# Cross-attention block: the first sweep's chunks of a step are issued only between its scores and its products with V

### What is the reference?

```python
# B=8 batches, S=256 queries, 1601 keys, D=128, 16 heads of 8, fp32
q = split_heads(layernorm(x) @ Wq + bq)
k = split_heads(ctx @ Wk + bk)
v = split_heads(ctx @ Wv + bv)
scores = einsum('bhqd,bhkd->bhqk', q, k) / sqrt(8) + mask
attn = softmax(scores, axis=-1)
y = merge(einsum('bhqk,bhkd->bhqd', attn, v)) @ Wo + bo
x = x + tanh(g_xattn) * y
x = x + tanh(g_ffn) * ffn(layernorm(x))     # 8-bit weights, LoRA, gelu
```

### Which lines change?

The chunks of both half steps of a step are given out by its first half, and the second half gets none. Number and order of the chunks stay the same, and VectorE's program takes them in the same order. By the formula a unit's 13 steps had, between scores and products, 1,1,0,0,1,1,1,0,1,1,1,0,0 chunks, and behind the products 0,1,1,1,0,0,1,1,0,0,1,1,1; after the change they have 1,2,1,1,1,1,2,1,1,1,2,1,1 and none.

```diff
         def chunks_ahead(half):
 
             def pos(n):
                 return CHUNKS * (n + 2 * LEAD) // (2 * KT)
-            return range(pos(half), pos(half + 1))
+
+            return range(pos(half), pos(half + 2)) if half % 2 == 0 else range(0)
```

### What does the profiler show before the change?

How to read it: one execution, slowest core, us unless ns; L and a number is a source line. 1 busy time by engine, 2 the same in 40 slices (tenths; PEclk the granted TensorE clock), 3 DMA queues, 4 the chain that set the end, 5 groups by cost and what they waited for, 6 DMA issues and landing times.

```text
span 770.6 us, 17412 instructions
## 1 busy us (share of the span) xinstructions
PE 643.6 (84%) x6821; PEld 276.3 (36%) x6821; DVE 623.0 (81%) x729; ACT 557.7 (72%) x1120; POOL 230.7 (30%) x357
## 2 busy tenths in 40 slices
PE   0454584536999999999999999999999999998998
PEld 0243463401333333333333333333333333332477
DVE  5898297558899989989998998999999899995232
ACT  0354374501798988888888898888888889888553
POOL 2982053031232323223323222432322252242100
PEclk9978688755999999999999999999999999999899
DMA  7115996983034223223422323332233223200001
GB/s 247 43 57 154 328 276 179 264 199 74 3 72 100 45 44 87 45 58 68 92 45 45 88 51 59 64 89 44 45 88 61 60 54 87 45 2 2 1 14 43
DMA packets 74569, 66.05 MB, mean 86 GB/s; under 512 B 9052, under 2 KB 63364, under 8 KB 74487
## 3 DMA queue, kind: packets, MB, share of 16 engines
q1 hardware_dynamic: 72822, 64.80, 34.6%
q10 hardware_dynamic: 1664, 0.12, 0.1%
HBM read 43.79 MB, written 20.79 MB: 84 GB/s over the span
## 4 chain that ended last, share of the span: by engine, by line
PE 60%; DVE 13%; ACT 12%; issue 5%; DMA 4%; SPq 3%; POOL 2%; ACTq 0%; POOLq 0%; DVEq 0%
PE ps L1184 24%; PE ps L1166 16%; PE ps L1116 12%; ACT pt L748 11%; DVE mx_part L874 3%; DMA k_scr<-k_pool 3%; DVE v_op L845 2%; PE ps L1224 2%; PE ps L1237 2%; SPq L380 1%; DVE k_pool L847 1%; DMA x_all<-in_x 1%; PE ps L1141 1%; PE ps L1206 1%; DMA v_scr<-v_op 1%
## 5 line engine op out<-in xcount | busy, mean ns | idle before, releaser
L874 DVE TENSOR_REDUCE mx_part<-ps 128x2 f32<-128x800 f32 (+1 forms) x512 | 484.6, 988 | 55.3 <-PE ps L1116 53.8
L748 ACT ACTIVATE pt<-ps 128x512 f32<-128x512 f32 (+1 forms) x832 | 451.9, 596 | 80.7 <-PE ps L1166 61.4
L1184 PE MATMUL ps<-pt,v_op 128*32 128x256 f32 (+1 forms) x3328 | 268.5, 394 | 7.8 <-issue 7.8
L1116 PE MATMUL ps<-k_op,q_ops 54*128 54x400 bf16 (+1 forms) x1024 | 178.8, 346 | 27.6 <-POOL work L543 16.9
L1166 PE MATMUL ps<-q_ops,k_op 54*128 54x256 bf16 (+1 forms) x1664 | 164.4, 276 | 11.6 <-ACT pt L748 5.3
L1184 PEld LDWEIGHTS ps<-pt,v_op 128*32 128x32 f32 (+1 forms) x3328 | 66.7, 108 | 104.2 <-issue 62.3
L1116 PEld LDWEIGHTS ps<-k_op,q_ops 54*128 54x128 bf16 x1024 | 49.7, 94 | 143.2 <-issue 79.3
L1166 PEld LDWEIGHTS ps<-q_ops,k_op 54*128 54x128 bf16 (+1 forms) x1664 | 55.3, 96 | 121.0 <-ACT pt L748 116.4
L557 POOL CAST mx_bf<-mx_t 8x128 bf16<-8x128 f32 x32 | 9.1, 284 | 258.3 <-ACT mx_t L713 258.3
L1063 PE MATMUL ps<-work,w_qkv 128*128 128x512 f32 (+1 forms) x64 | 32.7, 596 | 43.2 <-ACT work L670 31.9
L579 POOL TENSOR_TENSOR o_inv<-work,one_neg 128x8 f32<-128x8 f32 x32 | 52.7, 1646 | 22.3 <-ACT work L728 22.3
(11 more groups left out here) (158 smaller groups left out, 515.8 us busy)
## 6 DMA issues: line engine op xcount, KB each, us to landing
k_scr<-k_pool SPq DMA_DIRECT2D x24, 400.2 KB, 5.9
k_op<-k_scr SPq DMA_DIRECT2D x64, 150.1 KB
k_op<-k_scr SPq DMA_DIRECT2D x64, 100.1 KB
work<-in_ctx SPq DMA_DIRECT2D x8, 768.0 KB
v_scr<-v_op SPq DMA_DIRECT2D x8, 768.0 KB
q_ops<-q_scr SPq DMA_DIRECT2D x128, 48.0 KB
v_in<-v_scr SPq DMA_DIRECT2D x8, 768.0 KB
k_op<-k_scr SPq DMA_DIRECT2D x64, 50.0 KB
```

Source lines behind the costliest of these rows:

```text
L748: act.activation(pt[0:r, slot, hb * BANK:(hb + 1) * BANK], bank(step_bank(g, t, hb))[0:r, :], ACT.Exp).then_inc(exp_done, 1)
L874: nc.vector.tensor_reduce(mx_part[:, g % 2, :, pr, qt, n], ps[:, 2 * (c % 2):2 * (c % 2) + 2, 0:hi - lo], AX.X, ALU.max).then_inc(s1_done, 1)
L1116: m = nc.tensor.matmul(outs[hb], q1_op[half(hb, 0, KR), slot, pr, qt * P:(qt + 1) * P], kv_k[half(hb, 0, KR), slot, pr, lo:hi], start=(arm ...
L1184: m = nc.tensor.matmul(bank(PV_BANK)[32 * h:32 * h + 32, 0:S], v_op[0:r, g, t, h, :], pt[0:r, (KT * g + t) % 4, (h % 2) * BANK + (h // 2) ...
```

### What were the times without the change?

| what | value |
|---|---|
| median of 3 runs | 771.15 us (766.52 to 771.64) |
| the profiled execution | 772.43 us, span 770.6 us |
| PE busy | 643.6 us (84%) |
| DVE busy | 623.0 us (81%) |
| ACT busy | 557.7 us (72%) |
| 450 to 500 us: PE, DVE, ACT busy | 48.13, 46.05, 44.43 us of 50 |
| granted TensorE clock there | 1.00 of full speed |

### What did the forecast say?

No engine alone was taken to limit the attention stage: ScalarE and TensorE form a chain, VectorE has little slack. Per unit 0.5 us lost less 0.38 returned, +0.12 times 32 units, about +4 us, gave 775 us, range 763 to 789.

### Did it help?

The edit cost 1.9% of the run time.

| | before | after |
|---|---|---|
| median | 770.91 us (766.52 to 771.64, 4 runs) | 783.91 us (783.36 to 787.0, 4 runs) |
| ratio | | 1.0188, 95% interval 1.0148 to 1.0227 |
| profiled execution: time, span | 772.43, 770.6 us | 787.0, 785.2 us |
| first to last turned maxima (31 units) | 178.2 to 699.5: 521.3 us | 176.1 to 712.2: 536.1 us |

The change made the kernel 13.0 us slower. The forecast was 775 us. The traces put the whole loss between the first and the last turned maxima, in the attention stage: 14.8 us there, against 14.6 us of span between these two profiled executions. The granted TensorE clock from 200 to 650 us was 1.00 of full speed in both, so the clock is no part of the loss there.

What follows compares the result with a forecast made beforehand.

Steps and rivals of the forecast that it cites:

- the second chunk of a pair waits for VectorE and holds up products and next scores: Attention steps with two chunks ahead of the products: steps 6 and 10 together lose about 0.4 us per unit.
- step 1 loses 0.1: Attention step 1, two chunks ahead of the products, VectorE ahead there: a loss of 0.1 us per unit.
- 0.38 us per unit comes back: Attention steps with no chunk left before the next scores: 0.3 us where maxima are turned, 0.08 or so in other single steps.
- The sum: Attention stage: 0.5 us lost minus 0.38 returned, net +0.12 us per unit, times 32 units about +4 us.
- the likeliest of the three outcomes: Whole kernel: within 1% at chance 0.48, against 0.15 for faster and 0.37 for slower by over 1%.
- The strongest way to the other side: Attention stage: second chunk seldom finds VectorE late, only the 0.38 us per unit stays as gain: 12 us, 759 us.

### Why the prediction had the right direction and the wrong size

The cause: TensorE works in order. A chunk (a part of the next unit's first sweep, two matmuls into one of two pairs of PSUM banks) may start only when VectorE has reduced the chunk before last, and after the change that wait stands ahead of the products with V. Before, such a chunk stood behind them, and the products filled the time. Three steps of a unit's 13 became longer, step 2 by 0.21, step 6 by 0.11, step 10 by 0.16 us, 0.48 of the 0.51 us by which a unit of the attention stage grew (16.70 to 17.21 us). Of the 31 stretches between turned maxima the 29 inner ones grew by 0.51 us each, 14.8 us in the two traces, and the two at the ends cancel out; the medians differ by 13.0 us (770.9 to 783.9). What shows the cause: with VectorE's reductions halved (0.53 instead of 0.95 us each) and TensorE's order as after the change, the kernel took 766.7 us; the order before with the same halved reductions took 767.0 us. The difference of 13 us was gone, and both had units of 16.7 us.

Point by point (a pair is two chunks in one step, as steps 1, 6 and 10 have them after the change):

- That the second chunk of a pair waits for VectorE and holds up products and next scores: right in steps 6 and 10. Forecast were 0.4 us for the two together, measured 0.27. In the unit read row by row step 10 grew by only 0.09 (1.26 to 1.35 us), because the fifth reduction of its run ended 462.19 - 461.73 = 0.46 us behind the start of its scores, where the forecast took over 457.14 - 456.46 = 0.68 from the trace before. Step 6's own delay is part of this: those scores came 4.19 us behind the start of the run of reductions instead of 4.06. The five reductions also took 4.65 us instead of the estimated 4.75. In every fourth unit, where VectorE sums squares between its reductions, step 10 grew by 0.36; the forecast had no term for that.
- That step 1 loses 0.1: wrong place. After the change step 1 lost nothing, and the loss came one step later, 0.21 in step 2: its single chunk, now ahead of the products too, needs the first of the pair's two reductions. The forecast looked at second chunks only. With the second chunks of all pairs put back behind the products the kernel still took 783.0 us, as steps 2, 7 and 11 then waited for VectorE instead; with only step 2's chunk put back, step 2 fell from 1.35 to 1.15 us and the kernel to 780.4.
- That 0.38 us per unit comes back where no chunk stands ahead of the next scores, 0.3 of it in the step that turns the maxima (step 3): wrong, and the step that failed. Nothing came back. Step 3 lasted 1.64 us before and after, and single steps stayed at 1.14 or 1.15. The next scores were not waiting for that chunk but for ScalarE. The scores go through a ring of three PSUM banks, and in step 3 one of them goes to the maxima, so the next scores need both exponentials of the step before to be done. The trace before shows this already, exponentials up to 447.87 + 1.09 = 448.96 and scores at 449.01:

```profile
447.87 1.09 ACT L748 ACTIVATE pt<-ps 128x512 f32<-128x512 f32 x2
...
449.01 0.11 PEld L1166 LDWEIGHTS ps<-q_ops,k_op 54*128 54x128 bf16 x4 [0.21 <-ACT pt L748]
```

After the change, with no chunk behind the products, the distance is the same:

```profile
452.52 0.39 PE L1167 MATMUL ps<-q_ops,k_op 54*128 54x256 bf16 x4
...
453.01 1.09 ACT L749 ACTIVATE pt<-ps 128x512 f32<-128x512 f32 x2 [0.27 <-PE ps L1167]
...
453.21 0.64 PE L1185 MATMUL ps<-pt,v_op 128*32 128x256 f32 x8
...
454.15 0.12 PEld L1167 LDWEIGHTS ps<-q_ops,k_op 54*128 54x128 bf16 x4 [0.78 <-ACT pt L749]
...
454.65 1.09 ACT L749 ACTIVATE pt<-ps 128x512 f32<-128x512 f32 x2 [0.41 <-PE ps L1167]
```

Scores at 452.52, exponentials from 453.01 to 454.10, next scores at 454.15. The chunk that stood behind the products there before had used idle time of TensorE, and so had those of the other single steps: with halved reductions, where no chunk waited, each step was as long in the one order as in the other. The 0.41 us for which ScalarE idled before the next exponentials, read as time to be won, is there after the change too (454.65): it is the time from the scores to their exponentials.

- The sum: 0.5 us lost and 0.38 returned per unit were forecast, 0.51 lost and nothing returned were measured. The term that was mis-sized is the return; with the return at nothing the same sum would have given 771 + 32 x 0.5 = 787 us. That the losses came out right as a whole is luck: steps 6, 10 and 1 together lost 0.27 instead of 0.5, and the rest lay mainly in step 2, which had no term. So net 0.12 us per unit was forecast and 0.51 measured: 775 us against 783.9, inside the range of 763 to 789, while the likeliest of the three outcomes, within 1%, did not come.
- The strongest way to the other side, that VectorE would seldom be late, came true in step 1 alone: steps 6 and 10 waited, and with only the pairs moved ahead the kernel took 791.4 us.

Two pages of the Trainium skill bear on this. "TensorE: Matmul & The Clock Gate", in its part on packing small matmuls, says that matmuls start and end in program order with no reordering. The trace agrees: in step 10 the products, whose exponentials had ended by about 458.78 + 4 x 0.57 = 461.06, started at 462.51, behind the second chunk's load at 462.24. "VectorE: DVE Perf Modes", in the section on the TRN2 errata, gives 120 cycles plus one for each element at 0.96 GHz for a source in PSUM. By that estimate a reduction of 800 elements takes 0.96 us and one of 400 elements 0.54; the traces show 0.95 and 0.53 apiece within a run of them, and 0.99 and 0.57 as the mean length of one.

What stays open: whether a third pair of banks for the chunks would free the order of its price. All eight banks that the kernel declares are in use (four for the chunks, three in the ring, one for the products), and it was not tried.

### What carries over to other kernels?

In an in-order instruction stream put an operation that may have to wait for a slower engine behind independent work that can run meanwhile, not ahead of it; whether a place is free depends on how far the other engine is behind at that moment, so undoing part of a reordering can cost more than all of it (791 against 784 us). Before you count an instruction that was moved away as time won, ask what released the next one: if that was another engine, the instruction stood in idle time and gives nothing back. Lay out the lengths of the steps side by side; totals of two kernels may agree (784 and 783 us) while different steps pay.

### What was not expected of the hardware?

Nothing of the chip itself behaved unexpectedly. One label deserves care: the wait of 0.37 us in step 2 is put down to "issue", though the chunk started 0.16 us after the reduction that it needed had ended (451.48 and 451.64), and with that chunk behind the products it was gone.
